# First sequence of an attention and feed-forward kernel: residual steps behind the chunk loop, statistics of the next rows in other chunks

## The diff under test

In the first sequence the four residual steps stand behind the chunk loop and no longer in chunks 12 to 15, the low parts of queries 1 and 2 are made ahead of the last two evictions of the feed-forward result and no longer behind them, and SyncE issues the loads of `bout_bc`, `dscale_bc` and `oscale_c` ahead of storing the row scales. In all sequences but the last, the statistics of the next rows are taken two tiles a chunk in chunks 5 and 6 (before: one a chunk in chunks 4 to 7), `moments` stands in chunk 7 (before: 8), and `roots` and `scales` in chunk 8 (before: 9).

```
+STATS_AT = 5
...
                 if first:
+                    sp.wait_ge(bias_q_mm, 1)
+                    small(bout_bc[:], b_out.partition_broadcast(P), scales_in)
+                    small(dscale_bc[:], down_scale.partition_broadcast(P), scales_in)
+                    small(oscale_c[:], output_scale.partition_broadcast(P), scales_in)
                     store_scales()
                     sp.wait_ge(up_signed, H)
                     sp.wait_ge(down_signed, H)
                     load_cols()
                     spread_scales()
-                    sp.wait_ge(bias_q_mm, 1)
-                    small(bout_bc[:], b_out.partition_broadcast(P), scales_in)
-                    small(dscale_bc[:], down_scale.partition_broadcast(P), scales_in)
-                    small(oscale_c[:], output_scale.partition_broadcast(P), scales_in)
                     sp.wait_ge(wout_set, K)
...
-                    if not last and c == 9:
+                    if not last and c == STATS_AT + 3:
                         roots(b + 3, slice(0, R))
...
                     if not last:
-                        if 4 <= c < 4 + R:
-                            if c == 4:
-                                dve.wait_ge(x_rows_in, b * (16 * R) + 16 * R)
-                            step(row_stats(c - 4, x_rows[c - 4]))
-                        if c == 4 + R:
+                        if c == STATS_AT:
+                            dve.wait_ge(x_rows_in, b * (16 * R) + 16 * R)
+                        if STATS_AT <= c < STATS_AT + 2:
+                            for t in (2 * (c - STATS_AT), 2 * (c - STATS_AT) + 1):
+                                step(row_stats(t, x_rows[t]))
+                        if c == STATS_AT + 2:
                             landed(base, count[0])
                             moments(base, slice(0, R))
-                        if c == 5 + R:
+                        if c == STATS_AT + 3:
                             scales(base, b + 3, slice(0, R))
...
-                    at = H - R if first else H - 2 * R
-                    if at <= c < at + R:
-                        residual(base, b, c - at)
+                    if not first and H - 2 * R <= c < H - R:
+                        residual(base, b, c - (H - 2 * R))
                 if not last:
                     dve.wait_ge(z_set, b * K + 2 * K)
+                if first:
+                    for r in range(R):
+                        residual(base, b, r)
                 landed(base, count[0])
                 ffn_scaled(b, 0)
                 ffn_scaled(b, 1)
                 ffn_added(b, 0)
                 ffn_added(b, 1)
                 query_lo(b, 0)
+                if first:
+                    query_lo(b, 1)
+                    query_lo(b, 2)
                 ffn_scaled(b, 2)
                 ffn_scaled(b, 3)
                 ffn_added(b, 2)
                 ffn_added(b, 3)
-                query_lo(b, 1)
-                query_lo(b, 2)
+                if not first:
+                    query_lo(b, 1)
+                    query_lo(b, 2)
                 query_lo(b, 3)
```

## What the kernel has to compute

```
xn = layernorm(x)
# attention: a second layernorm, projections, a sum over rows, a gate on the query
Xn = layernorm(xn) * gamma + beta
Q, K, V = split(Xn @ W_in + b_in)                 # 512 -> 3 x 512
K, V = rotary(K), rotary(V)                       # on half of the features
A = 0.5 * sum_rows(K / |K| * V / |V|) + 0.5       # one number per feature
attn = (A * Q) @ W_out + b_out + xn
# feed-forward with the signs of the weights, 512 -> 2048 -> 512
ffn = (relu(xn @ sign(up).T * up_scale) @ sign(down).T) * down_scale * output_scale
out = x + attn + ffn
```

## The kernel as it stood

| | |
|---|---|
| median of three runs | 851.69 us (848.96 to 851.8) |
| the profiled execution's own time | 851.02 us |
| span of the profile | 849.2 us |
| PE (TensorE) busy | 833.7 us, 98% |
| DVE (VectorE) busy | 509.3 us, 60% |
| ACT (ScalarE) busy | 302.9 us, 36% |
| hidden split, L645, on DVE, mean of 128 | 704 ns |
| chain that ended last: PE, DVE, DMA | 93%, 4%, 2% |

### Its profile

How to read it: one execution, slowest core, us unless ns; L and a number is a source line. 1 busy time by engine, 2 the same in 40 slices (tenths; PEclk the granted TensorE clock), 3 DMA queues, 4 the chain that set the end, 5 groups by cost and what they waited for, 6 DMA issues and landing times.

```text
span 849.2 us, 10972 instructions
## 1 busy us (share of the span) xinstructions
PE 833.7 (98%) x3682; PEld 686.5 (81%) x3682; DVE 509.3 (60%) x990; ACT 302.9 (36%) x563; POOL 115.1 (14%) x142
## 2 busy tenths in 40 slices
PE   6999799999999999999999999999999999999998
PEld 4888588888888888888888888888888888888886
DVE  7955765657466574746748366484664756556323
ACT  3765132432334332433323334143331432324322
POOL 5376002100030000400013000120002200021000
PEclk9999999999999999999999999999999999999999
DMA  7555303100121002110040100400004100010001
GB/s 275 174 179 165 103 26 124 50 26 1 49 99 49 25 0 94 54 49 25 0 148 0 49 25 0 148 25 25 25 6 142 49 2 23 34 66 1 1 1 49
DMA packets 27524, 50.70 MB, mean 60 GB/s; under 512 B 3952, under 2 KB 4080, under 8 KB 27504
## 3 DMA queue, kind: packets, MB, share of 16 engines
q1 hardware_dynamic: 27504, 50.45, 17.5%
HBM read 42.02 MB, written 8.42 MB: 59 GB/s over the span
## 4 chain that ended last, share of the span: by engine, by line
PE 93%; DVE 4%; DMA 2%; SPq 0%; issue 0%; ACT 0%; DVEq 0%; ACTq 0%
PE bank L794 13%; PE bank L795 13%; PE bank L796 13%; PE bank L858 13%; PE bank L859 13%; PE bank L869 13%; PE bank L870 13%; DMA res<-in_x 1%; DVE win_lo L576 1%; PE bank L878 1%; DMA res<-in_w_in 0%; SPq L193 0%; DVE xz L559 0%; DVE xz L558 0%; DVE res L654 0%
## 5 line engine op out<-in xcount | busy, mean ns | idle before, releaser
L869 PE MATMUL bank<-down_sign,hid_hi 128*128 128x512 f32 x512 | 199.8, 390 | 5.7 <-DVE hid_lo L645 5.7
L858 PE MATMUL bank<-zt_hi,up_sign 128*128 128x512 f32 x512 | 200.2, 391 | 0.0
L870 PE MATMUL bank<-down_sign,hid_lo 128*128 128x512 f32 x512 | 199.6, 390 | 0.0
L859 PE MATMUL bank<-zt_lo,up_sign 128*128 128x512 f32 x512 | 199.3, 389 | 0.0
L430 ACT ACTIVATE full<-bank,uscale_c 128x512 f32<-128x512 f32 x128 | 88.2, 689 | 243.4 <-PE bank L859 238.2
L645 DVE TENSOR_TENSOR hid_lo<-full,hid_hi 128x512 fp32r<-128x512 f32 x128 | 89.4, 704 | 134.6 <-ACT hid_hi L431 134.6
L869 PEld LDWEIGHTS bank<-down_sign,hid_hi 128*128 128x128 f32 x512 | 96.1, 188 | 27.0 <-DVE hid_lo L645 7.0
L870 PEld LDWEIGHTS bank<-down_sign,hid_lo 128*128 128x128 f32 x512 | 96.2, 188 | 20.0
L858 PEld LDWEIGHTS bank<-zt_hi,up_sign 128*128 128x128 f32 x512 | 96.2, 188 | 19.7
L859 PEld LDWEIGHTS bank<-zt_lo,up_sign 128*128 128x128 f32 x512 | 96.1, 188 | 19.8
L794 PE MATMUL bank<-win_hi,zt_hi 128*128 128x512 f32 x256 | 100.8, 394 | 0.3 <-DVE zt_lo L569 0.3
(11 more groups left out here) (116 smaller groups left out, 1031.1 us busy)
## 6 DMA issues: line engine op xcount, KB each, us to landing
res<-in_x SPq DMA_DIRECT2D x8, 1024.0 KB, 7.4
out<-res SPq DMA_DIRECT2D x32, 256.0 KB, 2.0
xz<-in_x_cols SPq DMA_DIRECT2D x7, 1024.0 KB, 5.6
xz<-in_up SPq DMA_DIRECT2D x16, 256.0 KB, 3.9
xz<-in_down SPq DMA_DIRECT2D x16, 256.0 KB, 3.8
kvb<-in_x SPq DMA_DIRECT2D x14, 256.0 KB, 2.8
kvb<-row_scales SPq DMA_DIRECT2D x7, 512.0 KB, 3.6
res<-in_w_in SPq DMA_DIRECT2D x8, 256.0 KB, 4.8
```

The costliest lines, as they stand in the source:

```text
L858: mm(bank[:], up_sign[:, c, k, :], zt_hi[:, k, :], start=(k == 0), stop=False)
L859: last = mm(bank[:], up_sign[:, c, k, :], zt_lo[:, k, :], start=False, stop=(k == K - 1))
L869: mm(banks[r][:], hid_hi[:, c % HID_SLOTS, s], down_sign[:, c, :], start=(c == 0), stop=False)
L870: last = mm(banks[r][:], hid_lo[:, c % HID_SLOTS, s], down_sign[:, c, :], start=False, stop=(c == H - 1))
```

## Timing with the edit

The kernel now needs 0.85% less time.

The kernel after takes 843.78 us in the median of four runs (842.78 to 844.36), the kernel before 850.88 us (848.96 to 851.8): a ratio of 0.9915, with a 95% interval of 0.9894 to 0.9935, so about 7.1 us saved. The profiled execution took 844.36 us with a span of 842.5 us (before: 849.2). PE is busy for 831.6 us, 99% of the span.

What follows compares the result with a forecast made beforehand. TensorE, busy in 98% of the span, was taken as the bound. Waits of 5.7 us plus 1.5 us of slow matmuls made 7.2 us saved, perhaps 0.2 given back: 851.7 - 7.0 = 844.7 us, range 842.3 to 848.0.

Steps and rivals of the forecast that it cites:

- three waits of TensorE: End of the first sequence: TensorE's three waits for VectorE's split of the hidden rows, 5.7 us, would be saved.
- an estimated 1.5 us of matmuls: Behind the last wait, some eight matmuls start 0.43 us apart instead of 0.23; about 1.5 us more would be saved.
- took 0.2 us off: Of the 7.2 us saved, perhaps 0.2 us would be given back.
- 4.2 us of work a chunk: First sequence's late chunks: split 0.70, normalising pair and residual pair 1.24 on VectorE, against TensorE's sixteen matmuls, 3.6 us.
- taking the residual pair of 1.24 us and the wait for its load out of the loop: First sequence's chunk loop: this would leave VectorE 3.0 us per chunk, under TensorE's 3.6.
- the earlier row scales: Row scales some 4 us earlier, so the normalising step, which started at 87.32 after waiting, no longer holds up the chunk.
- The four pairs behind the loop: Four residual pairs, 5.0 us, move behind the loop, beside the query projection of 48 matmuls or 11 us.
- the rival by which they would do so: Residual pairs delay query splits; TensorE waits about 5 us before the output projection, slows again: 851 us; within 0.5% had 0.12.
- Earlier statistics: Other seven sequences: TensorE waits for nothing there, so earlier statistics bring nothing.
- drawing two query splits forward: First two output rows can't start before the query projection ends; with two splits drawn forward the third is ready then.

## Looking back

### Why the prediction was right, and which of its reasons was not

**The main cause.** In the kernel before, VectorE's single queue came to the loads of the next row scales and of the residual rows before they had landed, near the end of the first sequence's chunk loop: it stood still for 3.0 us ahead of 87.32 and for 3.0 us ahead of 93.04. The hidden splits of the last three chunks (the subtractions that leave the low part of the hidden rows, which TensorE's down projection needs) stand behind those waits, and TensorE waited for each, 5.7 us in all. The change takes the statistics of the next rows one chunk earlier; the row scales hang on them, and the residual load stands behind the row scales on SyncE's queue. That alone took the kernel from 850.7 to 844.74 us. Moving the residual work out of the loop is a second cure for the same lateness: alone it reached 845.79 us, and putting that work back into the loop of the changed kernel left the time where it was, 843.76 against 843.78 us. The cures overlap. By the stretch of the trace from the first matmul of the bias query (a small product half-way through the chunk loop) to the first of the query projection, which leaves the uneven start of the program out, they save 5.6 and 5.1 us alone and 7.1 together, and then no wait is left in it.

| kernel | time, us | stretch, us | first residual pair, us behind the bias query | waits for the hidden split, us |
|---|---|---|---|---|
| before | 850.7 | 34.4 | 93.04 - 71.15 = 21.9 | 5.7 |
| small loads first alone | 848.81 | 31.7 | 90.83 - 71.11 = 19.7 | 3.8 |
| statistics earlier alone | 844.74 | 28.8 | 88.02 - 71.18 = 16.8 | 1.2 |
| after, residual back in the loop | 843.76 | 27.8 | 87.51 - 71.68 = 15.8 | 0.2 |
| residual moved alone | 845.79 | 29.2 | behind the loop | 1.3 |
| after | 843.78 | 27.3 | behind the loop | none |

The time of the last row comes from the first set of runs, in which before took 850.88 us; the others share one set.

Among the three changed kernels that keep the residual pairs in the loop, a start of the first pair 2.9 us earlier shortens the stretch by 2.9, and 1.0 us earlier by 1.0. From before to the first of them 2.2 us earlier give 2.7; the extra half microsecond are matmuls at the lower clock.

**The sum came out close, and in part by luck.** The prediction saved 7.0 us, 851.7 to 844.7; measured are 7.1 us, from 850.88 (a fourth run moved the median of before) to 843.78, with an interval of some 5.5 to 9.0 us. It counted three waits of TensorE, 5.7 us, and an estimated 1.5 us of matmuls at 0.43 instead of 0.23 us behind the last wait, and took 0.2 us off. The three waits in the trace of before:

```profile
94.97 0.50 PE L869 MATMUL bank<-down_sign,hid_hi 128*128 128x512 f32 x1 [1.80 <-DVE hid_lo L645]
99.06 0.50 PE L869 MATMUL bank<-down_sign,hid_hi 128*128 128x512 f32 x1 [1.95 <-DVE hid_lo L645]
103.09 0.50 PE L869 MATMUL bank<-down_sign,hid_hi 128*128 128x512 f32 x1 [1.94 <-DVE hid_lo L645]
```

Start to start the three waits cost 92.78 to 94.97, 96.71 to 99.06 and 100.76 to 103.09, less 0.23 us each: 6.2 us. The profile's idle time is shorter because a matmul's record, 0.39 us, lasts longer than the 0.23 us between starts. The Trainium skill says in Perfetto Trace Analysis, Identifying the Most-Contended Engine, that matmul busy time is no good measure of how close a kernel is to its peak, because matmuls are pipelined; the rows here agree that they are, with records of 0.39 us at starts 0.23 us apart. The first matmul behind each wait cost another 0.1 us, and the slow ones 0.5 us inside the stretch and 1.1 us behind it. In the two profiled executions this makes 7.1 + 1.1 us, less 1.5 us by which the bias query happened to start later: 6.7 us between spans of 849.2 and 842.5. That start is not the change's: over six traces it lies between 71.11 and 72.67, and the kernel with the same start-up code and the residual steps back in the loop has 71.68. In the profiled execution of after TensorE waited 0.73 us ahead of 18.26 and 0.95 us ahead of 20.17, and its granted clock was then 0.50, the 1.2 GHz level, from 22.00 to 23.60; the mean granted clock was 0.998 there and 1.000 in the other three runs. So what was counted gives 7.1 + 1.1 = 8.2 us in these traces where the prediction had 7.2, and that the medians still differ by 7.1 us, a tenth from the forecast, is luck.

**The reason that failed.** The prediction explained the three waits by VectorE having 4.2 us of work a chunk where TensorE needs 3.6, and named first, as the cure, taking the residual pair of 1.24 us and the wait for its load out of the loop. With that pair put back into all four chunks of the changed kernel VectorE still took 4.04 us a chunk, and TensorE waited once, for 0.2 us. TensorE's 3.6 us a chunk also ends with the last up projection: in after the last three down projections start 1.8 us apart (94.52, 96.33, 98.15), so what counts there is how far ahead the splits are. The account closes in numbers, with the split of chunk 15 in before and its down projection in after:

```profile
102.35 0.68 DVE L645 TENSOR_TENSOR hid_lo<-full,hid_hi 128x512 fp32r<-128x512 f32 x1
98.15 0.39 PE L877 MATMUL bank<-down_sign,hid_hi 128*128 128x512 f32 x1
```

In after the split of chunk 15 ends at 96.71 and its down projection starts at 98.15: a lead of 1.4 us. The residual pairs back in the loop stretch the way from the split of chunk 12 to that of 15 from 10.9 us (85.14 to 96.02) to 12.6 (84.15 to 96.78), 1.75 us, so they use up that lead and little more. The two waits for loads add 6.0: 6.0 + 1.75 - 1.4 = 6.3 us late, and in before that split ended at 103.03, 6.4 us after the 96.63 at which TensorE, unhindered, would have wanted it (71.15 + 98.15 - 72.67). By this sum the residual pairs still made 1.75 of the 7.75 us that VectorE lost in before, where the waits had used up the lead; without those waits they cost 0.5 us of the stretch. The prediction named both waits, but treated the earlier row scales as an addition to the residual move, where the earlier statistics alone did at least as much: 5.6 against 5.1 us. Which of the two is the larger is not shown: in the one trace of the residual move the broadcast of the row scales took 7.5 us to land against 5.8 before, with the same loads in the same order.

**What held.** The row scales were forecast some 4 us earlier: their store moved from 8.9 to 4.5 us behind the bias query. The four pairs behind the loop were put at 5.0 us and took 4.8 (98.98 to 103.80). They did not delay the output projection: TensorE shows no wait there, so the rival by which they would do so, at 851 us, did not come. Earlier statistics were to bring nothing to the other sequences: their attention sums on TensorE come 102.50 us apart in both kernels (164.85 and 267.35; 158.15 and 260.65).

**What did not matter.** The prediction said that drawing two query splits forward makes the third ready in time. With the residual steps moved and the query splits in their old order, TensorE waited for nothing ahead of the output projection either, so nothing of the saving is shown to come from that order; the order was not tried alone.

### What to carry to other kernels

Where one engine's queue holds urgent work and side work, ask first which of its items waits for a load, and what that load hangs on: 6.0 us of waiting made three hidden splits late, while 0.4 us too much work a chunk, without those waits, cost one wait of 0.2 us and 0.5 us of the stretch. Here shortening the chain of loads at its head (the statistics, 4.3 us earlier) also moved the residual load behind it on the same queue: with this edit alone it was issued 8.8 us behind the bias query instead of 12.5. Two cures of one lateness don't add up: undo each half by itself before crediting either.

### What was not expected of the hardware

TensorE's clock did not fall behind every train of waits. Behind three waits (1.80, 1.95 and 1.94 us of idle time, with 1.9 us of matmuls between them) it was at 0.50 in before; behind two such waits, 1.86 and 1.96 us, in the run with the small loads first it stayed at full speed:

```profile
102.80:106.00 3.20, 3.20 (x15) 2.63 (x15) 3.06 (x6) 0.24 (x1) 0.00 (x0) 1.00 0.00 0
96.00:102.80 6.80, 4.02 (x16) 3.03 (x17) 6.70 (x9) 0.00 (x0) 0.00 (x0) 1.00 0.00 0
```

These are single executions. The mean granted clock was below 1.000 in 11 of the 13 other runs of the kernel before and in three of the ten runs with the small loads first, and at the start of the profiled execution of after it fell behind two shorter waits, 0.73 and 0.95 us. What decides it is not shown.

The two paces, 0.43 and 0.23 us for 512 columns, agree with the two levels of the clock. The Trainium skill, TensorE: Matmul & The Clock Gate, in "Wait — 56ns, not 53.3ns?", gives 426.7 and 215.7 ns start to start; the slow one is met, the fast one is 0.23 us here (99.96, 100.19, 100.42 in after).

The time from issue to landing of the same 1 MB residual load went from 9.3 us before to 8.0 with the earlier statistics alone, 8.5 with the small loads first alone and 5.9 in after. Before, it was issued 2.3 us behind the broadcast of the row scales (83.68 - 81.42), with three small loads between them; in after the small loads had gone ahead and it came 2.8 us behind the broadcast (81.42 - 78.64). The traces of the two residual edits, which keep the order of before and of after, have 9.5 and 6.1 us. So the same load took over 3 us longer in one order of the queue than in the other; that what stood with it in the queue is the cause is likely, but was not tested by itself.
